# Late pair table in 16 VectorE steps, a four-deep output ring and TensorE's table work ahead of the products, in a layer-norm, attention-like and top-2 expert kernel

## The edit

The store ring of output adds gets a fourth buffer (`TH_`), and an add waits for the scatter of four tiles before. The late table has 16 steps up to its transpose where it had 29: slot numbers (`slots_of`), the sums with `qrow` and the constants are worked out ahead by the early table after its own end, three sums are one reduction over a 4-part tile, pairs of operations are fused, and the 28 x 28 comparison of run numbers is made once at tile 4, in other memory. `side` takes seven steps a tile where it took nine. The slot register of a tile's bias is loaded ahead of `side` instead of behind it. TensorE takes `ranks`, `rows` and `ids` in front of a tile's products instead of behind the products of the tile before (tiles 8, 11 and 16; before, behind 7, 11 and 15). GpSimd issues up to four placements of token numbers a tile instead of three, and asks for gathers of tiles from 20 on from J = 16 as before.

```diff
-        YO = [CW, CKV, S1]
+        YO = [CW, CKV, S1, TH_]
...
-        cnt = sb("cnt", [128, NP])
+        qq = sb("qq", [128, 3 * NP])
+        cnt = qq[:, 0:NP]
...
-        RM_J, TT_J, IT_J = 7, 11, 15
-        NEAR = IT_J + 1
+        RM_J, TT_J, IT_J = 8, 11, 16
+        NEAR = IT_J
...
-            for t in range(NJ - 3, NJ):
-                e.wait_ge(dout[t % 3], nth(t, 3))
+            for t in range(NJ - 4, NJ):
+                e.wait_ge(dout[t % 4], nth(t, 4))
...
-                for _ in range(3):
+                for _ in range(4):
...
-            def xb(J):
+            def bias_at(J):
                 if J == 0:
                     v.wait_ge(s["rt"], tab_done[0])
                 if J == EARLY:
                     v.wait_ge(s["rt"], tab_done[1])
-                at = ((v.value_load(tw[0:1, J:J + 1], min_val=0, max_val=7) + 2) & 7) * 512
+                return ((v.value_load(tw[0:1, J:J + 1], min_val=0, max_val=7) + 2) & 7) * 512
+
+            def xb(J, at):
                 v.wait_ge(dwb[J % 8], 2 * nth(J, 8))
                 v.wait_ge(s["xn"], J + 1)
                 x1_ = XG[J % NXG][:, 0:512]
@@ -835,11 +838,11 @@
             def ya(J):
                 v.wait_ge(s["MM"], J + 1)
                 v.wait_ge(s["xb"], J + 1)
-                if J >= 3:
-                    v.wait_ge(dout[J % 3], nth(J - 3, 3))
+                if J >= 4:
+                    v.wait_ge(dout[J % 4], nth(J - 4, 4))
                 else:
-                    v.wait_ge(s[("den", "y", "HT")[J]], T)
-                v.tensor_tensor(YO[J % 3], YB[J % 3][:, :], XG[J % NXG][:, 0:512], ALU.add).then_inc(s["ya"], 1)
+                    v.wait_ge(s[("den", "y", "HT", "s1")[J]], T)
+                v.tensor_tensor(YO[J % 4], YB[J % 3][:, :], XG[J % NXG][:, 0:512], ALU.add).then_inc(s["ya"], 1)
...
+            def slots_of(q4, c):
+
+                ready()
+                v.tensor_scalar(c, runq[:, :], 0.125, 1.0 / 16 - 0.5, ALU.mult, ALU.add).then_inc(s["rt"], 1)
+                yield
+                ready()
+                v.tensor_scalar(c, c, MAGIC, MAGIC, ALU.add, ALU.subtract).then_inc(s["rt"], 1)
+                yield
+                ready()
+                v.scalar_tensor_tensor(out=q4[:, 2, :], in0=c, scalar=-8.0, in1=runq[:, :],
+                                       op0=ALU.mult, op1=ALU.add).then_inc(s["rt"], 1)
+                yield
+                ready()
+                v.scalar_tensor_tensor(out=q4[:, 1, :], in0=qnum[:, :], scalar=16.0, in1=q4[:, 2, :],
+                                       op0=ALU.mult, op1=ALU.add).then_inc(s["rt"], 1)
+                yield
...
-                before = (B[:, 16 * 512:16 * 512 + NP * NP] if late else XGA[:, 0:NP * NP]).rearrange("p (q o) -> p q o", o=NP)
+                before = (blk(18, 2) if late else XGA)[:, 0:NP * NP].rearrange("p (q o) -> p q o", o=NP)
...
-                ready()
-                v.tensor_scalar(f, f, MAGIC, MAGIC, ALU.add, ALU.subtract).then_inc(s["rt"], 1)
-                yield
                 if late:
-                    ready()
-                    v.tensor_tensor(f, f, tkn[:, :], ALU.subtract).then_inc(s["rt"], 1)
+
+                    ready()
+                    v.scalar_tensor_tensor(out=f, in0=f, scalar=MAGIC, in1=tkn[:, :],
+                                           op0=ALU.add, op1=ALU.subtract).then_inc(s["rt"], 1)
                     yield
                     ready()
                     v.tensor_scalar(f, f, 1.0, None, ALU.max).then_inc(s["rt"], 1)
@@ -956,27 +974,21 @@
                     v.tensor_reduce(col, f, AX.X, ALU.add).then_inc(s["rt"], 1)
                     yield
                     ready()
-                    v.tensor_scalar(col, col, gone, float(NP + 5 - LATE), ALU.add, ALU.add).then_inc(s["rt"], 1)
-                    yield
-                    ready()
-                    v.tensor_scalar(c, runq[:, :], col, None, ALU.is_gt).then_inc(s["rt"], 1)
-                    yield
-                    ready()
-                    v.tensor_tensor(f, f, c, ALU.add).then_inc(s["rt"], 1)
-                    yield
-
-                    for n in range(2):
-                        v.wait_ge(dx1st[n], nth(T - 2 + n, 2))
-                    ready()
-                    v.tensor_tensor(before, other(runq[:, :]), of(runq[:, :]), ALU.is_le).then_inc(s["rt"], 1)
-                    yield
-                    ready()
+                    v.scalar_tensor_tensor(out=f, in0=runq[:, :], scalar=col, in1=f,
+                                           op0=ALU.is_gt, op1=ALU.add).then_inc(s["rt"], 1)
+                    yield
+
+                    ready()
+                    v.wait_ge(s["bef"], 1)
                     v.tensor_tensor(before, before, other(f), ALU.mult).then_inc(s["rt"], 1)
                     yield
...
                     ready()
-                    v.tensor_tensor(c, tkn[:, :], beg, ALU.subtract).then_inc(s["rt"], 1)
-                    yield
-                    ready()
-                    v.tensor_tensor(q4[:, 0, :], c, qrow[:, :], ALU.add).then_inc(s["rt"], 1)
+                    v.tensor_tensor(q4[:, 0, :], qrow[:, :], beg, ALU.subtract).then_inc(s["rt"], 1)
                     yield
...
-                ready()
-                v.tensor_copy(q4[:, 1, :], qnum[:, :]).then_inc(s["rt"], 1)
-                yield
-                ready()
-                v.tensor_copy(q4[:, 2, :], runq[:, :]).then_inc(s["rt"], 1)
-                yield
+                    yield from slots_of(q4, c)
                 ready()
                 v.tensor_scalar(ge, end, jcol[:, 0:1], None, ALU.is_le).then_inc(s["rt"], 1)
                 yield
                 ready()
-                v.tensor_scalar(gb, beg, jcol[:, 0:1], None, ALU.is_le).then_inc(s["rt"], 1)
-                yield
-                ready()
-                v.tensor_tensor(gb, gb, ge, ALU.subtract).then_inc(s["rt"], 1)
-                yield
-                ready()
-                v.tensor_tensor(o4, q4, gb.unsqueeze(1).broadcast_to([128, 3, NP]), ALU.mult).then_inc(s["rt"], 1)
-                yield
-                ready()
-                v.tensor_reduce(c3, o4, AX.X, ALU.add).then_inc(s["rt"], 1)
-                yield
-                ready()
-                v.tensor_tensor(rowi[:, :], c3[:, 0:1], jcol[:, :], ALU.add).then_inc(s["rt"], 1)
-                yield
-                ready()
-                v.scalar_tensor_tensor(out=ge, in0=beg, scalar=jcol[:, 0:1], in1=newq[:, :],
+                v.scalar_tensor_tensor(out=gb, in0=beg, scalar=jcol[:, 0:1], in1=ge,
+                                       op0=ALU.is_le, op1=ALU.subtract).then_inc(s["rt"], 1)
+                yield
+                ready()
+                v.tensor_tensor(o4[:, 0:3, :], q4, gb.unsqueeze(1).broadcast_to([128, 3, NP]),
+                                ALU.mult).then_inc(s["rt"], 1)
+                yield
+                ready()
+                v.scalar_tensor_tensor(out=o4[:, 3, :], in0=beg, scalar=jcol[:, 0:1], in1=newq[:, :],
                                        op0=ALU.is_equal, op1=ALU.mult).then_inc(s["rt"], 1)
                 yield
                 ready()
-                v.tensor_reduce(fl, ge, AX.X, ALU.add).then_inc(s["rt"], 1)
-                yield
-                ready()
-                v.tensor_scalar(sl, c3[:, 2:3], 0.125, 1.0 / 16 - 0.5, ALU.mult, ALU.add).then_inc(s["rt"], 1)
-                yield
-                ready()
-                v.tensor_scalar(sl, sl, MAGIC, MAGIC, ALU.add, ALU.subtract).then_inc(s["rt"], 1)
-                yield
-                ready()
-                v.scalar_tensor_tensor(out=sl, in0=sl, scalar=-8.0, in1=c3[:, 2:3],
-                                       op0=ALU.mult, op1=ALU.add).then_inc(s["rt"], 1)
-                yield
-                ready()
-                v.scalar_tensor_tensor(out=col, in0=c3[:, 1:2], scalar=16.0, in1=sl,
-                                       op0=ALU.mult, op1=ALU.add).then_inc(s["rt"], 1)
-                yield
-                ready()
-                v.scalar_tensor_tensor(out=col, in0=fl, scalar=8.0, in1=col,
+                v.tensor_reduce(c4, o4, AX.X, ALU.add).then_inc(s["rt"], 1)
+                yield
+                ready()
+                v.tensor_tensor(rowi[:, :], c4[:, 0:1], jcol[:, :], ALU.add).then_inc(s["rt"], 1)
+                yield
+                ready()
+                v.scalar_tensor_tensor(out=col, in0=c4[:, 3:4], scalar=8.0, in1=c4[:, 1:2],
                                        op0=ALU.mult, op1=ALU.add).then_inc(s["rt"], 1)
                 yield "rows"
...
+                    yield from slots_of(q4, c)
+                    ready()
+                    v.tensor_tensor(qrow[:, :], tkn[:, :], qrow[:, :], ALU.add).then_inc(s["rt"], 1)
+                    yield
+                    ready()
+                    v.tensor_scalar(tkn[:, :], tkn[:, :], MAGIC, None, ALU.add).then_inc(s["rt"], 1)
+                    yield
+                    ready()
```

(62 more changed lines are left out.)

## What the kernel has to compute

```python
def _L0_attn_ref(x, w_qkv, w_swiglu, w_out):
    qkv = jnp.einsum('btd,ed->bte', rms_norm(x), w_qkv)
    q, k, v = jnp.split(qkv, 3, axis=-1)
    q = rms_norm(q); k = rms_norm(k)
    w = jnp.exp(k); kv = w * v
    w = jnp.cumsum(w, axis=1); kv = jnp.cumsum(kv, axis=1)
    y = jax.nn.sigmoid(q) * (kv / (w + 1e-06))
    u, g = jnp.split(jnp.einsum('bte,fe->btf', y, w_swiglu), 2, axis=-1)
    return x + jnp.einsum('btd,ed->bte', u * jax.nn.silu(g), w_out)

def _L0_ffn_ref(hidden_states, weight, bias, router_weight, router_bias):
    logits = flat @ router_weight.T + router_bias      # 8 experts, K = 2
    _, topk_idx = jax.lax.top_k(jax.nn.softmax(logits, axis=-1), K)
    y = jnp.einsum('th,ehk->tek', flat, weight) + bias[None]
    sel = jnp.take_along_axis(y, topk_idx[:, :, None], axis=1)
    return sel.sum(axis=1).reshape(b, s, h)

x = x + _L0_attn_ref(_layernorm(x), ...)
x = x + _L0_ffn_ref(_layernorm(x), ...)
```

## Baseline

| what | value |
|---|---|
| time, median of 3 | 1650.22 us (1646.36 to 1650.23) |
| profiled execution, time | 1648.84 us |
| profiled execution, span | 1646.9 us |
| granted TensorE clock, mean | 0.99 |
| TensorE matmul busy | 1582.4 us (96%) |
| VectorE busy | 1209.3 us (73%) |
| GpSimd busy | 973.8 us (59%) |
| ScalarE busy | 568.0 us (34%) |
| the chain that ended last | PE 69%, POOL 8%, DVE 7%, issue 7% |

### One profiled run, no edit

One profiled execution on the slowest core, in us unless ns is written; L12 is line 12 of the kernel. 1 busy time (PEld: TensorE's weight loads), 2 busy tenths in 40 slices (PEclk: granted clock), 3 DMA queues, 4 the chain that ended last, 5 costly groups with the idle time before them and its releaser, 6 DMA issues.

```text
span 1646.9 us, 27356 instructions
## 1 busy us (share of the span) xinstructions
PE 1582.4 (96%) x7986; PEld 1289.9 (78%) x7986; DVE 1209.3 (73%) x2436; ACT 568.0 (34%) x1088; POOL 973.8 (59%) x1253
## 2 busy tenths in 40 slices
PE   7899999999999999999999999989999868899998
PEld 4788888888888888888888888768888756678776
DVE  7777778877876787778778867897887665556665
ACT  4333333333333333333333333323333223334332
POOL 3545666575667566765665576567554365556663
PEclk9999999999999999999999999999999989999999
DMA  7122333334333333333433343343423498499885
GB/s 245 35 92 91 116 135 128 123 110 166 116 116 116 116 141 116 129 134 126 143 131 116 116 142 115 116 141 116 141 98 130 149 303 281 155 371 369 309 301 182
DMA packets 135386, 258.56 MB, mean 157 GB/s; under 512 B 18519, under 2 KB 19297, under 8 KB 135242
## 3 DMA queue, kind: packets, MB, share of 16 engines
q1 hardware_dynamic: 118442, 222.62, 39.0%
q0 software_dynamic: 16800, 34.21, 6.1%
HBM read 316.28 MB, written 101.11 MB: 253 GB/s over the span
## 4 chain that ended last, share of the span: by engine, by line
PE 69%; POOL 8%; DVE 7%; issue 7%; DMA 2%; ACT 2%; another core or an unknown queue 1%; SPq 0%; DVEq 0%; POOLq 0%; ACTq 0%
PE pK L1284 3%; POOL token_scratch L424 3%; PE pK L1286 3%; PE pK L1285 3%; PE pH L1268 3%; PE pQ L1286 3%; PE pV L1284 3%; PE pV L1286 3%; PE pV L1285 3%; PE pQ L1285 3%; PE pQ L1284 3%; PE pG L1284 3%; PE pO L1286 3%; PE pG L1286 3%; PE pO L1284 3%
## 5 line engine op out<-in xcount | busy, mean ns | idle before, releaser
L765 DVE RECIPROCAL B<-B 128x512 f32<-128x512 f32 x64 | 214.6, 3353 | 2.2
L371 POOL TENSOR_SCALAR sa<-ss,hinv,ep 128x1 f32<-128x1 f32 x128 | 45.2, 353 | 200.9 <-ACT B L559 200.3
L456 POOL DMA_INDIRECT out_dram<-B,tab x91 | 97.1, 1067 | 110.4 <-DVE B L842 73.8
L385 POOL TENSOR_TENSOR F<-B,F 128x512 fp32r<-128x512 f32 x64 | 82.8, 1294 | 129.3 <-ACT F L581 129.3
L411 POOL TENSOR_TENSOR B<-B 128x512 f32<-128x512 f32 x112 | 143.4, 1301 | 0.0
L416 POOL TENSOR_TENSOR R<-B,R 128x512 fp32r<-128x512 f32 x112 | 142.0, 1288 | 0.0
L365 POOL TENSOR_SCALAR B<-B,nm,r 128x512 f32<-128x512 f32 x64 | 49.2, 769 | 109.1 <-DVE B L793 108.7
L1284 PE MATMUL pG<-R,F 128*128 128x512 f32 x256 | 106.4, 416 | 1.7 <-POOL F L385 1.7
L1284 PE MATMUL pK<-R,F 128*128 128x512 f32 x256 | 106.9, 418 | 0.4 <-DVE F L725 0.4
L1284 PE MATMUL pU<-R,F 128*128 128x512 f32 x256 | 106.4, 415 | 0.0
L1284 PE MATMUL pV<-R,F 128*128 128x512 f32 x256 | 100.3, 392 | 1.4 <-DVE B L739 1.4
(11 more groups left out here) (249 smaller groups left out, 4516.2 us busy)
## 6 DMA issues: line engine op xcount, KB each, us to landing
R<-pair_weights SPq DMA_DIRECT2D x91, 2048.0 KB
pair_weights<-R SPq DMA_DIRECT2D x112, 512.0 KB, 3.9
B<-in_wm SPq DMA_DIRECT2D x112, 256.0 KB
B<-pair_biases SPq DMA_DIRECT2D x91, 256.0 KB
x_scratch<-B SPq DMA_DIRECT2D x64, 264.0 KB
B<-in_x SPq DMA_DIRECT2D x64, 256.0 KB
B<-in_xt SPq DMA_DIRECT2D x32, 256.0 KB
XTB<-in_xt SPq DMA_DIRECT2D x32, 256.0 KB
```

Of the source, the lines that this page charges most:

```text
L371: p.tensor_scalar(sa[:, r, j:j + 1], ss[:, r, j:j + 1], hinv[:, 0:1], ep[:, r:r + 1], ALU.mult, ALU.add).then_inc(s[f"ra{j}"], 1)
L385: p.tensor_tensor(fr(3)[0], DD, fr(2)[1], ALU.subtract).then_inc(s["yl"], 1)
L456: p.indirect_dma_start(od, bass.IndirectOffsetOnAxis(ap=idx[:, J:J + 1], axis=0), YO[J % 3], None, bounds_check=T * 128 - 1, oob_is_err=Fa ...
L765: v.reciprocal(DD, DD).then_inc(s["rec"], 1)
```

## Measured

New time over old: 1.0025, so close to no change.

The changed kernel takes 1653.93 us, median of 37 runs (1650.13 to 1660.05), where the kernel before takes 1649.94 us (37 runs, 1644.4 to 1655.81). The ratio is 1.0025, with a 95% interval of 1.0017 to 1.0033: 4 us slower, where 15 us faster had been forecast. The profiled execution has a span of 1652.0 us, 5.1 us above that of the kernel before.

The account below looks back on a forecast made before the run. The prediction took the tail's 91 gated tiles to be bound by TensorE's products. It expected 9 us back from the first stretch, about 4 from the next and 2 later, together 15 us: 1635 us, range 1623 to 1646.

Parts of the forecast that it names:

- The forecast gain of the output ring: Tail: a fourth store buffer covers all but the longest of VectorE's output-add waits, 15.5 us in six; no separate gain given.
- the 9 and 4 us expected from tiles 5 to 41: Tail: 9 us back of about 24 lost in the first 14 tiles, about 4 of 10 in the next 23.
- a possible delay of GpSimd's own stores: Tail: four placement issues a tile on GpSimd delay its stores; a reason for no more than 15 us, no own size.
- the stall behind the table: Tail: TensorE waits 3.8 us behind a late-table stretch ahead of the adds; mostly gone, within the 9 us.
- the 4 us forecast for tiles 19 to 41: Tail, 23 tiles from 1390.6 us: about 4 us back of the 10 lost against the fully busy pace.
- the 2 us behind them: Tail behind 1553.5 us, where TensorE idles another 2 us: 2 us expected back.
- The bound by the DMA engines: Tail's first and third stretch: DMA engines 0.94 and 0.98 busy, so weights may be missing; gain no more than 15 us.
- the way to the other side: Tail: DMA engines limit weights and stores, stalls reappear, placements crowd GpSimd; about 1652 us; chance of within 0.3% 0.10.

## Review

### Why the prediction was wrong

The change gave the late table of tile numbers 16 vector steps instead of 29, a fourth output buffer, and the table's TensorE work an earlier place; it was forecast to take 15 us off 1650, and it costs 4 us (ratio 1.0025, 1.0017 to 1.0033). Two things are to be explained: why the kernel became slower, and why the 15 us did not come.

**The measured slowdown is, for 2.9 us at least, two vector steps in a slot where TensorE waits for VectorE.** In the main loop, at token tile 54, two steps of the early table now stand in front of the gate product. They take 1.29 and 1.15 us, while GpSimd works, where two others took 0.24 and 0.87, and make VectorE 1.41 us later; TensorE waits 2.5 us instead of 1.2, and its clock falls to half for 3.4 us. Together that is 2.9 us, 1.3 of the wait and the rest of the clock, from token tile 55 on. With these two steps moved behind the gate the kernel takes 1649.8 us (ratio 1.0005, 0.9991 to 1.0018), the time before the change, and the 2.9 us are gone from its main loop; that the last 1 us goes with them is by the medians and not clear of noise. The prediction's sum had no term for the main loop, although the change re-orders the early table there. That term was missing.

**The forecast gain of the output ring (its part of the 9 and 4 us expected from tiles 5 to 41) rested on a wait ascribed to the wrong releaser.** That VectorE's output add waits for the row store three tiles back, 15.5 us in six waits, was taken from an unnamed releaser by elimination, because the product's record had ended. The record of a matmul ends before its increment arrives. ScalarE's copy of a transposed tile, which waits for TensorE alone, is released at the same moment (1332.48 beside 1332.39 us), so the longest of the waits, 6.1 us, was for TensorE's increment. With the ring of four as the only change the kernel takes 1649.6 us where 1650.2 were measured beside it (ratio 1.0002, 0.9989 to 1.0015): no effect is seen.

**What holds the tail's first tiles is GpSimd's rows of indirect transfers.** TensorE tells the other engines by semaphore increments that a product is done. In the changed kernel 49 of 74 of them are recorded late during such rows, none of 795 in the main loop, and 5 of 132 elsewhere in the tail, where the receiving engine began before the recorded increment in all 5, so that these are records lost by the trace. Without the twelve placements of token numbers, which GpSimd issues as indirect transfers, the changed kernel takes 1640.3 us, 13.7 less, and the 14 tiles from tile 5 on take 60.5 us instead of 74.4. With the placements issued but every index out of bounds it gains nothing on the kernel before (ratio 1.0002, and 73.4 us for the 14 tiles), so it is not what they write. With plain GpSimd work of equal length in their place it takes 0.996 of before (66.1 us for the 14 tiles), and no increment is late during it, so it is not that GpSimd is busy; of the 5.6 us left to 60.5, part is the plain work's own cost, as it slows VectorE's table steps. The issue of indirect transfers accounts for 8.3 to 13.9 us. The prediction had counted four placements a tile only as a possible delay of GpSimd's own stores. The change makes one hold worse: thirteen transfers in a row from 1350.8 to 1367.4 us hold tile 11's increment for 6.5 us, where it was late by 3.4 us before. The row is not longer than it was (seventeen, from 1341.3 to 1364.6, with gaps up to 0.7 us), but it ends 4.5 us behind tile 11's products instead of 1.6. With three placements a tile again it took 2.2 us less, which the intervals allow to be chance.

**A saving in the table's tiles is there, and hidden.** Products of tile 11 end 0.1 us and those of tile 12 1.4 us earlier than in the kernel before, though they set out 3.1 us later: 4.5 us won. Then 6.7 us are lost up to the end of tile 13: TensorE waits 4.57 us in front of it and runs at half clock behind the wait. With the placements left out of both kernels the 14 tiles take 60.5 us after and 66.8 before the change. So the prediction's term that the stall behind the table would mostly go held in kind, at about 6 us (one trace each, on two chips), and was given back to the stall behind it. Which part of the change earns it was not run: the fewer steps, the seven steps a tile, the earlier register load and TensorE's table work ahead of the products were only measured together. Nor was it run why the 4 us forecast for tiles 19 to 41 and the 2 us behind them did not come (87.4 us after, 86.4 before; 77.9 after, 76.5 before).

**The bound by the DMA engines played no part.** The prediction held its sum down, and put 1652 us as the way to the other side, because the DMA engines were 0.94 to 0.98 busy and each stall would reappear for want of weights. The measured 1653.9 us is near that by luck: without placements the changed kernel's 14 tiles ran at a DMA share of 0.96 and still took 14 us less. What that side had right is that the placements on GpSimd cost time and that a stall reappears.

Open stays by what path GpSimd's issue holds TensorE's increments, and how long a pause frees them: most came 0.5 to 2.2 us after the end of a row, and a quarter to a third inside one. A crowded memory path is not needed for it: while an increment was held in the kernel before, from 1323 to 1328 us, 9 to 58 DMA packets ended in each microsecond, where 150 to 190 are usual in the microseconds around. Rows of gathers and stores alone hold increments too: with the placements left out, a tile's increment in the 14 tiles is late by 3.9 us at most.

### What to carry to other kernels

When two engines that share one producer are released at the same moment, suspect that the producer's increment came late, whatever its record says, and look at that before adding buffers for another wait. Long rows of indirect transfers on GpSimd are to be kept away from tiles whose products hand over every 3 us. Filling the gaps with plain work is no remedy: broken up so, the rows cost less up to tile 13 (50.1 us against 57.0), but the kernel took 1659.5 us. A step moved in a side chain lands in some slot of the main loop: check the slot where TensorE already waits, since a wait of 2.5 us there also cost 1.6 us of clock.

### What was not expected of the hardware

- TensorE's increments arrive 0.01 us after the recorded end of the matmul in the main loop (0 of 800 late), but up to 9.6 us late during indirect transfers in a row (tile 5 of the kernel before: ended 1322.90, raised 1332.36). VectorE and ScalarE each raised one of theirs in that time (1325.3), 0.02 us or less after its end.
- Beside 4-byte scattered writes to DRAM some DMA packets of 2 to 4.2 KB took over 0.9 us (74 packets between 1318 and 1390 us, 57 of them of 2 KB; 4 with nothing written), and no cost of that shows in tiles 5 to 18 (74.4 us against 73.4, one trace each).
- A VectorE product of 84 elements took 0.24 us alone and 1.29 us beside GpSimd's 128x512 operations; one of 784 elements 0.97 us alone and 2.56 us beside them.
